# Three gate operations of the two expert stages, on GpSimd instead of VectorE

### Which function is being tuned?

```python
def _L0_ffn_ref(x, gate_w, gate_b, w1, w2, w3):
    logits = jnp.einsum('bsd,de->bse', x, gate_w) + gate_b
    probs = jax.nn.softmax(logits, axis=-1)
    top_probs, top_idx = jax.lax.top_k(probs, 2)
    top_probs = top_probs / jnp.sum(top_probs, axis=-1, keepdims=True)
    dispatch = jnp.sum(jax.nn.one_hot(top_idx, n_experts, dtype=x.dtype) * top_probs[..., None], axis=-2)
    h1 = jnp.einsum('bsd,edh->bseh', x, w1)
    h2 = jnp.einsum('bsd,edh->bseh', x, w2)
    hidden = jax.nn.silu(h1) * h2
    expert_out = jnp.einsum('bseh,eho->bseo', hidden, w3)
    return jnp.einsum('bseo,bse->bso', expert_out, dispatch)
```

### What was edited?

After the two shares are made from the tanh on VectorE, the three remaining operations (marks of the best times the first share, marks of the second best times the second share, and their sum, written in the order of the transposed gates) are issued by GpSimd, with the same semaphores. GpSimd does them in the same unit (22 in the first expert stage, 24 in the second), behind the addition of that unit. VectorE waits for the gates of the sample before ahead of writing the marks again.

```diff
+            def make_gates(n):
+                pool.wait_ge(gate_step, n * gate_steps + gate_steps - 2)
+                nc.gpsimd.tensor_tensor(best[:, :, :], best[:, :, :], per_token(share1, experts), ALU.mult
+                                        ).then_inc(gate_step, 1)
+                nc.gpsimd.tensor_tensor(second[:, :, :], second[:, :, :], per_token(share2, experts), ALU.mult
+                                        ).then_inc(gate_step, 1)
+                pool.wait_ge(gate_step, n * gate_steps + gate_steps)
+                at_least(pool, gates_turned, n)
+                nc.gpsimd.tensor_tensor(gates[:, 0:experts, :].rearrange("p e g -> p g e"), best[:, :, :],
+                                        second[:, :, :], ALU.add
+                                        ).then_inc(gates_ready, 1)
...
                     if u == at_norm and left:
                         norm(i + 1)
+                    if u == at_gates and left:
+                        make_gates(i + 1)
...
             def without_first(n):
                 step = in_turn(n, gate_steps - 11)
+                at_least(dve, gates_ready, n)
...
-            def make_gates(n):
+            def make_shares(n):
                 dve.wait_ge(tanh_ready, n + 1)
                 nc.vector.tensor_scalar(share1[:, :], tanh_half[:, :], 0.5, 0.5, ALU.mult, ALU.add
                                         ).then_inc(gate_step, 1)
                 nc.vector.tensor_scalar(share2[:, :], tanh_half[:, :], -0.5, 0.5, ALU.mult, ALU.add
                                         ).then_inc(gate_step, 1)
-                dve.wait_ge(gate_step, n * gate_steps + gate_steps - 2)
-                nc.vector.tensor_tensor(best[:, :, :], best[:, :, :], per_token(share1, experts), ALU.mult
-                                        ).then_inc(gate_step, 1)
-                nc.vector.tensor_tensor(second[:, :, :], second[:, :, :], per_token(share2, experts), ALU.mult
-                                        ).then_inc(gate_step, 1)
-                dve.wait_ge(gate_step, n * gate_steps + gate_steps)
-                at_least(dve, gates_turned, n)
-                nc.vector.tensor_tensor(gates[:, 0:experts, :].rearrange("p e g -> p g e"), best[:, :, :],
-                                        second[:, :, :], ALU.add
-                                        ).then_inc(gates_ready, 1)
...
                         if u == at_gates:
-                            make_gates(i + 1)
+                            make_shares(i + 1)
```

More of the change, by code:

```diff
@@ L356, in _ @@
             norm(0)
+            make_gates(0)
             each_sample(pool, samples, sample)
@@ L636, in _ @@
                     find_second(0)
-            make_gates(0)
+            make_shares(0)
             each_sample(dve, samples, sample)
```

### Where does the old version spend its time?

The page is one execution under the profiler, slowest core; times in us unless marked ns, Lnnn a source line. Parts: engine busy times, 40 slices in busy tenths (PEclk is TensorE's granted clock), DMA queues, the critical chain, the costliest instruction groups (busy, mean ns, idle before and its releaser), DMA issues. The chain is left out here.

```text
span 3845.5 us, 81269 instructions
## 1 busy us (share of the span) xinstructions
PE 3551.6 (92%) x27552; PEld 1462.4 (38%) x27552; DVE 2576.4 (67%) x4657; ACT 1838.7 (48%) x3213; POOL 1691.5 (44%) x1762
## 2 busy tenths in 40 slices
PE   5999969999999999999996899999699999999998
PEld 3555533333333333333332344444333333333333
DVE  5888858888888888888885566665344444444443
ACT  3555534444444444444443223232466666666665
POOL 4555524444444444444444233331454445445543
PEclk9999989999999999999998999999899999999999
DMA  1111134444444444444443677775333333333332
GB/s 65 50 56 50 51 103 106 106 106 106 106 106 106 106 106 106 106 106 106 106 103 80 110 119 116 117 118 91 90 92 85 72 86 91 88 73 82 91 92 53
DMA packets 244203, 356.38 MB, mean 93 GB/s; under 512 B 131248, under 2 KB 138288, under 8 KB 243376
## 3 DMA queue, kind: packets, MB, share of 16 engines
q1 hardware_dynamic: 239408, 345.65, 40.5%
q10 hardware_dynamic: 4608, 8.39, 0.8%
HBM read 308.09 MB, written 45.83 MB: 92 GB/s over the span
## 5 line engine op out<-in xcount | busy, mean ns | idle before, releaser
L338 POOL TENSOR_TENSOR F_total<-F_total,F_weighted 128x512 f32<-128x512 f32 x640 | 814.1, 1272 | 1310.1 <-DVE F_weighted L554 789.8
L687 PE MATMUL F_h_bank<-F_xs,F_w_hi 128*128 128x512 f16 x3072 | 1171.2, 381 | 27.5 <-DVE F_hidden L533 23.7
L688 PE MATMUL F_h_bank<-F_xs,F_w_lo 128*128 128x512 f16 x3072 | 1166.0, 380 | 0.0
L698 PE MATMUL F_o_bank<-F_hidden,F_w_out 128*64 128x512 f32 x4096 | 1005.7, 606 | 19.9 <-DVE F_hidden L533 17.2
L399 ACT ACTIVATE F_silu<-F_h_bank 128x512 f32<-128x512 f32 x1024 | 608.6, 597 | 799.6 <-PE F_h_bank L688 796.2
L533 DVE TENSOR_TENSOR F_hidden<-F_silu,F_h_bank 128x512 f32<-128x512 f32 x1024 | 685.6, 685 | 169.5 <-ACT F_silu L399 162.9
L395 ACT ACTIVATE F_hidden<-F_h_bank,F_b 128x512 f32<-128x512 f32 x1024 | 646.4, 686 | 317.1 <-PE F_h_bank L688 313.5
L687 PEld LDWEIGHTS F_h_bank<-F_xs,F_w_hi 128*128 128x128 f16 x3072 | 300.4, 98 | 662.8 <-issue 258.8
L1537 DVE TENSOR_TENSOR C_products<-C_y_bank,C_t 128x512 f32<-128x512 f32 x512 | 318.0, 684 | 223.3 <-PE C_y_bank L1599 223.3
L698 PEld LDWEIGHTS F_o_bank<-F_hidden,F_w_out 128*64 128x64 f32 x4096 | 242.7, 136 | 548.9 <-issue 415.8
L688 PEld LDWEIGHTS F_h_bank<-F_xs,F_w_lo 128*128 128x128 f16 x3072 | 301.0, 98 | 262.1 <-issue 2.2
(11 more groups left out here) (173 smaller groups left out, 3810.5 us busy)
## 6 DMA issues: line engine op xcount, KB each, us to landing
F_gate_bc<-gate_rows SPq DMA_DIRECT2D x768, 256.0 KB, 6.5
C_windows<-padded SPq DMA_DIRECT2D x256, 152.0 KB, 5.6
A_x_cm<-in_x SPq DMA_DIRECT2D x64, 128.0 KB, 2.7
A_x_half<-in_x SPq DMA_DIRECT2D x64, 128.0 KB, 2.6
rows<-A_out SPq DMA_DIRECT2D x32, 256.0 KB, 2.0
F_x_ln<-rows SPq DMA_DIRECT2D x32, 256.0 KB, 11.5
F_x<-rows SPq DMA_DIRECT2D x32, 256.0 KB, 5.3
rows<-F_y SPq DMA_DIRECT2D x32, 256.0 KB, 5.6
```

The lines of the kernel that those rows point to most:

```text
L338: nc.gpsimd.tensor_tensor(total[:, c, :], total[:, c, :], weighted[:, k % 2, :], ALU.add).then_inc(added, 1)
L687: nc.tensor.matmul(dst, w_hi[m][:, w:w + 128], cols, start=True, stop=False)
L688: nc.tensor.matmul(dst, w_lo[m][:, w:w + 128], cols, start=False, stop=True).then_inc(h2_ready if m else h1_ready, 1)
L698: last = nc.tensor.matmul(o_bank[64 * e:64 * e + 64, g % 2, :], w_out[:, column(u), :], hidden[:, u % ring, :], start=n < 2, stop=n >= upp ...
```

### How long did it take before?

| | |
|---|---|
| time, median of 3 runs | 3846.58 us (3845.68 to 3847.73) |
| profiled execution: its time, its span | 3847.28 us, 3845.5 us |
| TensorE (PE) busy | 3551.6 us, 92% |
| VectorE (DVE) busy | 2576.4 us, 67% |
| ScalarE (ACT) busy | 1838.7 us, 48% |
| GpSimd (POOL) busy | 1691.5 us, 44% |
| GpSimd's adds of 128x512, L338 | 640 of 1272 ns, 814.1 us |
| VectorE's gate operations, first stage, L517, L519, L523 | 292, 285, 390 ns, 32 of each |
| VectorE's gate operations, second stage, L517, L519, L523 | 226, 219, 275 ns, 32 of each |

### What was predicted before the run?

The prediction took TensorE to bound the first expert stage, waiting twice a sample for VectorE behind the gate operations. VectorE's 0.75 us sooner x 31 samples = 23 us gave 3824 us, range 3813 to 3843 us.

### What happened to the run time?

Run time went down by 0.65%.

| | before | after |
|---|---|---|
| time, median | 3847.09 us (3845.68 to 3847.73, 4 runs) | 3822.18 us (3819.38 to 3824.31, 4 runs) |
| ratio, 95% interval | | 0.9935 (0.9918 to 0.9953) |
| profiled execution: its time, its span | 3847.28 us, 3845.5 us | 3819.38 us, 3817.5 us |
| VectorE busy | 2576.4 us | 2530.3 us |
| GpSimd busy | 1691.5 us | 1759.1 us |

The kernel is 24.9 us faster by the medians, and 28.0 us in the two profiled executions. All 28 us lie in the first expert stage: between its first and its last turned gates, 31 samples, it takes 28.3 us less, 0.91 us for a sample. The second expert stage takes 0.5 us more over its 31 samples. (A turn is a transpose by TensorE. The two shares are the weights of a token's two best experts, and the hidden product is VectorE's product of the two halves of the hidden values.)

A forecast was written before the change was run, and what follows sets the result against it.

The forecast's parts named there:

- waited twice in each sample: First expert stage: TensorE waits for VectorE 0.53 us for unit 23's hidden values and 0.40 us for the residual.
- The sum: First expert stage: 31 samples x 0.75 us = 23 us, of which nearly all was expected.
- The term that was mis-sized: VectorE, second share's end to next hidden product: 0.78 us holds the three moved operations; following work some 0.75 us sooner.
- the hand-overs: GpSimd's gate operations, first expert stage: 0.25 us estimated for passing results on, within 1.55 us in all.
- The time given for the gates: First expert stage: GpSimd's gates there at about 1260.4, with TensorE wanting them at 1261.0.
- 0.6 us in hand: First expert stage: some 0.6 us between GpSimd's gates being there and TensorE wanting them.
- A late GpSimd: First stage: near 1.2 us per GpSimd operation, gates 1 us later, 31 us in all, 3878 us; chance of slower 0.09.
- expected to give nothing: Second expert stage: neither VectorE's saving of about 0.6 us nor GpSimd's slower operations should reach the end, behind ScalarE's copy.

### Why was the prediction right, and where a term was off?

**What bounds the kernel there.** The prediction took the first expert stage to be limited by TensorE, which waited twice in each sample for VectorE behind the gate operations: 0.53 us for the hidden values that its output products need, and 0.40 us for the residual, ahead of the turn (the transpose) of the gates. This held, and it is the main cause of the gain. VectorE's three gate operations stood between the second share (the second of the two expert weights, from which the gates are made) and the product of the hidden values that TensorE waited for. With them gone, VectorE starts that product 0.07 us after the start of the second share and not 0.94 us, TensorE's waits for the hidden values, 17.2 us in the kernel before, are gone, and the stage takes 28.3 us less over 31 samples. The kernel went from 3847.09 to 3822.18 us. With three operations of the same shapes put back on VectorE at that place, while GpSimd still made the gates, it took 3854.87 us beside 3845.21 us for the kernel before: it is VectorE's time ahead of the product that counts, and moving the gates to GpSimd shows no gain without it. The 9.7 us above the kernel before go with the two engines slowing each other there (0.30 us a sample).

**The size.** The sum was 0.75 us for a sample, 23 us for 31, and 3824 us. By the timelines the turn of the gates came 0.88 us sooner after the second share, 27.3 us for 31. The term that was mis-sized is VectorE's: it was read from the end of the second share to the start of the hidden product (0.78 us) less a small hand-over. But here VectorE started the product, which had nothing left to wait for, 0.07 us after the start of the second share, an operation of 0.16 us, and so before that had ended. What goes is therefore the distance from start to start, 0.94 us, less the 0.07 us that stay: 0.87 us, and not 0.75. That the median gained 24.9 us and the profiled execution 28.0 us lies within the spread of the runs after, 3819.38 to 3824.31 us. The interval of the ratio, 0.9918 to 0.9953, covers both sizes and the 23 us too, so the medians can't tell them apart; the timelines and the span of the stage do. That the forecast lies within 2 us of the median is in part luck, as its term was 0.13 us a sample too small.

**GpSimd in time.** The prediction estimated 0.40 us for each product on GpSimd, 0.5 us for the sum and 0.25 us for the hand-overs, 1.55 us from the shares to the gates. The trace has 404, 403 and 466 ns. From the end of the second share to the gates it is 1.39 us, so the hand-overs added 0.12 us and not 0.25; that it is 1.55 us from the start of the second share is chance. The time given for the gates, 1260.4 us, is also 0.1 us later than its own terms make it (1258.74 and 1.55 are 1260.29). Both slips were on the safe side. The prediction had 0.6 us in hand before TensorE would want the gates; measured, the gates are there 0.73 us before the turn starts and 0.58 us before the end of the residual, the last thing that the turn waits for. One more such operation on GpSimd brought the gates 0.23 us later and the time to 3817.24 us, no more than the changed kernel; with four more they came 1.31 us later, the time was 3842.61 us, and TensorE waited 0.90 us for GpSimd's gates. So the reserve is real and about as large as read. A late GpSimd, which the prediction named as the way to a slower kernel, does reach TensorE; but the operations took 0.40 us, a third of the 1.2 us of that case.

**The second stage.** It was expected to give nothing. Its residual does start 0.66 us sooner, counted from TensorE's turn of the summed outputs. But the turn of the residual's result still starts 3.69 us after that, behind TensorE's own output products, and the turn of the gates, behind a copy by ScalarE, 5.95 us after it in both kernels. With the change in the second stage alone the kernel took 3845.78 us, against 3845.21 us before (ratio 0.9992 to 1.0012).

### What carries over to other kernels?

An operation moved to a slower engine gains what it took on the path, if the slower engine delivers before the next thing that the consumer waits for; read that slack from the timeline as the time between the moved result and the last other input of its consumer, and it tells how much slower the new engine may be. Read what an operation costs its engine from start to start, not from end to start. The busy time that moves does not tell the gain: VectorE's fell by 46.1 us over the two stages, and only the stage where TensorE stood waiting behind it gave a gain.

### What did the runs show of the hardware?

GpSimd was 1.2 to 1.4 times slower than VectorE on these operations of 128x128: 403, 404 and 466 ns against 292, 285 and 390. The Trainium skill, GPSIMD Engine Reference, section "3.1 Elementwise — side-by-side cycle accounting", has GpSimd 1.96 times slower for an addition of 2048 columns. At the 128 columns measured here the ratio is smaller.

VectorE and GpSimd slowed each other where both read two operands from SBUF at the same time. With three spare operations on VectorE beside the gates on GpSimd, VectorE's second took 490 ns (285 in the kernel before) and GpSimd's first 507 ns (403 in the changed kernel), and the kernel took 3854.87 us and not 3845. In the first stage, where GpSimd adds 128x512, the first share of 128x8 on VectorE takes 0.86 us: in the timeline of the changed kernel it ends at 1246.02, the addition at 1246.00. In the second stage, with GpSimd idle, the same operation takes 0.16 us. The Trainium skill, SBUF — State Buffer, section "SBUF: two separate sides", says that GpSimd shares a pair of ports with VectorE's operations that read two operands from SBUF or run in a two-port mode, and that the one that starts first keeps the pair for its whole instruction. The end of the first share with GpSimd's addition agrees with that, though no trace here shows the mode of the share. The spare operations agree in part only: GpSimd's first started with 0.24 us of VectorE's first still to run, and waiting for all of it would make 0.64 us with its own 0.40, where 0.51 us were measured.

Beside the moved operations the hidden product, which reads one operand from PSUM, was not slower: two of them took 1.27 us there, and 1.28 us in the kernel before. So no cost to VectorE shows from GpSimd's work at that place.

The wait that the trace put on the load of the weights for the turn, 1.13 us for GpSimd's gates, was not the one that mattered: the gates had been there for 0.70 us when the load started, and with one more operation on GpSimd the time did not rise. The wait on the matmul itself, 0.28 us for the residual, named the right one.
